# Rescheduling an attention and expert-routing kernel: sends in single steps, maxima further ahead, paced stack loads, paired first projections

## What was changed

Five things are moved. Row maxima, their split, their turn and the load into the stack all come one slot earlier within a quad's five. The sends of a batch start two slots later (slots 22 to 41 behind it, where 20 to 39 were used), one or two to a slot, the first of a slot gated by the exponentials and the second by the value products; batch 5 has a denser table, which leaves its last two sends behind the loop. Stack loads are issued in slots 8 and 13 (they were 5 and 15), each held by the exponentials. The stages behind a batch spread to slot 22, with a shorter table for the batch before the last. The projections of batch 1 run in pairs on two PSUM banks. Some start-up steps (gates, bias) go to other slots.

```diff
@@ tables
-    ... store=(1, 4, 7, 10), stack=(5, 15),
-    onT=(2, 3), op=(4, 5), x1=(4, 5), x1_store=(11,), xs=(10,), ...
-    h2T=(9, 10), lg=(11,), route=(12, 13, 13, 14, 14, 15, 15, 16, 16, 17, 18, 18), cnt=(18,), key=(19,), zero=(3,),
+    ... store=(1, 4, 7, 10), stack=(8, 13),
+BEHIND_IT = dict(... h2T=(9, 10), lg=(11,), route=(12, 12, 13, 14, 14, 15, 16, 17, 17, 18, 21, 22), cnt=(19,), key=(20,))
+LAST_BUT_ONE = dict(... h2T=(8, 9), lg=(10,), route=(11, 11, 12, 12, 13, 13, 14, 15, 15, 16, 17, 18), cnt=(18,), key=(19,))
 SECOND = dict(
-    ... proj=(5, 7, 9, 11), sub=(6, 7, 8, 9, 10, 11, 12, 13), part=(5, 6, 7, 7, 8, 9, 9, 10, 11, 11, 12, 13),
-    store=(8, 10, 12, 14), stack=(11, 15), v=(13, 14, 15),
+    ... proj=(5, 5, 8, 8), sub=(6, 6, 7, 7, 9, 9, 10, 10), part=(5, 5, 6, 6, 7, 7, 8, 8, 9, 9, 10, 10),
+    store=(8, 8, 11, 11), stack=(9, 14), v=(11, 12, 13),
 )
@@ sends
-SEND = {20: 1, 21: 1, 22: 1, 23: 1, 24: 1, 25: 2, 26: 3, 27: 2, 28: 2, 29: 1, 30: 2, 31: 2, 32: 2, 33: 1, 34: 1,
-        35: 2, 36: 2, 37: 1, 38: 2, 39: 2}
+TWO_SENDS = (3, 4, 5, 7, 9, 10, 12, 13, 14, 16, 18, 19)
+SENDS = {slot: 1 + (slot % SLOTS in TWO_SENDS) for slot in range(22, 42)}
+SENDS_OF[B - 3] = {slot: 2 if slot < 34 else 1 for slot in range(22, 42)}
+SENDS_OF[B - 2] = {}
+SENDS_OF[B - 1] = {}
+            def send_some(bt, rows, now, slot):
+                for n, i in enumerate(rows):
+                    if n == 0:
+                        after(pool, "exp", now, 2 * slot)
+                    else:
+                        after(pool, "pv", now, 2 * slot)
+                    send(bt, i)
@@ maxima, one slot further ahead
-        FILLS = {4: [0, 1], 0: [2, 3], 1: [4, 5], 2: [6, 7], 3: []}
+        FILLS = {3: [0, 1], 4: [2, 3], 0: [4, 5], 1: [6, 7], 2: []}
-            q = g + 1 + (u == U - 1)
+            q = g + 1 + (u >= U - 2)
@@ scalar: load of the turned maxima
-                    if u == 3 and (g < QUADS - 1 or nxt):
+                    if u == 2 and (g < QUADS - 1 or nxt):
                         take_mT(*((now, g + 1) if g < QUADS - 1 else (nxt, 0)))
@@ tensor
-                    if u == 3 and ahead[0]:
+                    if u == 2 and ahead[0]:
                         turn_m(*ahead)
@@ vector
-                    if u == 2 and ahead[0]:
+                    if u == 1 and ahead[0]:
                         split_m(*ahead)
@@ stack loads
                     for bt, k in steps("stack", now, slot):
+                        after(sp, "exp", now, 2 * slot)
                         load_stack(bt, k)
@@ projections of batch 1 on two banks
+        def stage(bt, j):
+            return bC if bt.b == 1 and j % 2 else bA
```

More of the change, by code:

```diff
@@ L74, with in_turn @@
     load_x=(-14,), stats=(-11, -10), a_rstd=(-9,), a_norm=(-6,), a_mod=(-9,), hT=(-4, -3), proj=(-2, 1, 4, 7),
-    sub=(-1, 0, 2, 3, 5, 6, 8, 9), part=(-2, -1, 0, 1, 2, 3, 4, 5, 6, 7, 8, 9), store=(1, 4, 7, 10), stack=(5, 15),
-    v=(10, 12, 13),
+    sub=(-1, 0, 2, 3, 5, 6, 8, 9), part=(-2, -1, 0, 1, 2, 3, 4, 5, 6, 7, 8, 9), store=(1, 4, 7, 10), stack=(8, 13),
+    v=(10, 12, 13), zero=(3,),
+)
+BEHIND_IT = dict(
     onT=(2, 3), op=(4, 5), x1=(4, 5), x1_store=(11,), xs=(10,), stats2=(4, 5), c_rstd=(5, 6), xhat=(6, 7), norm2=(7, 8),
-    h2T=(9, 10), lg=(11,), route=(12, 13, 13, 14, 14, 15, 15, 16, 16, 17, 18, 18), cnt=(18,), key=(19,), zero=(3,),
+    h2T=(9, 10), lg=(11,), route=(12, 12, 13, 14, 14, 15, 16, 17, 17, 18, 21, 22), cnt=(19,), key=(20,),
+)
+LAST_BUT_ONE = dict(
+    onT=(2, 3), op=(4, 5), x1=(4, 5), x1_store=(9,), xs=(8,), stats2=(4, 5), c_rstd=(4, 5), xhat=(5, 6), norm2=(6, 7),
+    h2T=(8, 9), lg=(10,), route=(11, 11, 12, 12, 13, 13, 14, 15, 15, 16, 17, 18), cnt=(18,), key=(19,),
 )
 SECOND = dict(
-    load_x=(0,), stats=(0, 0), a_rstd=(1,), a_norm=(2,), a_mod=(1,), hT=(3, 4), proj=(5, 7, 9, 11),
-    sub=(6, 7, 8, 9, 10, 11, 12, 13), part=(5, 6, 7, 7, 8, 9, 9, 10, 11, 11, 12, 13), store=(8, 10, 12, 14),
-    stack=(11, 15), v=(13, 14, 15),
-)
+    load_x=(0,), stats=(0, 0), a_rstd=(1,), a_norm=(2,), a_mod=(1,), hT=(3, 4), proj=(5, 5, 8, 8),
+    sub=(6, 6, 7, 7, 9, 9, 10, 10), part=(5, 5, 6, 6, 7, 7, 8, 8, 9, 9, 10, 10), store=(8, 8, 11, 11),
+    stack=(9, 14), v=(11, 12, 13),
+)
+def in_turn(bt, n, per):
+    if bt.b > 1:
+        return divmod(n, per)
+    half, r = divmod(n, 2 * per)
+    k, j = divmod(r, 2)
+    return 2 * half + j, k
 def steps(name, now, slot):
@@ L101, in at, with behind, sends @@
     return [k for k, s in enumerate(AT[name]) if s == slot]
-SEND = {20: 1, 21: 1, 22: 1, 23: 1, 24: 1, 25: 2, 26: 3, 27: 2, 28: 2, 29: 1, 30: 2, 31: 2, 32: 2, 33: 1, 34: 1,
-        35: 2, 36: 2, 37: 1, 38: 2, 39: 2}
-assert sum(SEND.values()) == T * K
-SENT_BEFORE = {slot: sum(n for s, n in SEND.items() if s < slot) for slot in SEND}
+def behind(name, now, slot):
+    for b, where in ((now.b - 2, slot + SLOTS), (now.b - 1, slot)):
+        table = BEHIND_IT if b < B - 2 else LAST_BUT_ONE
+        for k, s in enumerate(table[name] if b >= 0 else ()):
+            if s == where:
+                yield batch(b), k
+TWO_SENDS = (3, 4, 5, 7, 9, 10, 12, 13, 14, 16, 18, 19)
+SENDS = {slot: 1 + (slot % SLOTS in TWO_SENDS) for slot in range(22, 42)}
+assert sum(SENDS.values()) == T * K
+SENDS_OF = [SENDS] * B
+SENDS_OF[B - 3] = {slot: 2 if slot < 34 else 1 for slot in range(22, 42)}
+SENDS_OF[B - 2] = {}
+SENDS_OF[B - 1] = {}
+def sends(now, slot):
+    for b, where in ((now.b - 3, slot + 2 * SLOTS), (now.b - 2, slot + SLOTS), (now.b - 1, slot)):
+        if b >= 0 and where in SENDS_OF[b]:
+            first = sum(n for s, n in SENDS_OF[b].items() if s < where)
+            yield batch(b), range(first, min(first + SENDS_OF[b][where], T * K))
 HALVES = (slice(0, T // 2), slice(T // 2, T))
@@ L170, in part_made @@
         def part_made(eng, bt, j, k):
-            order = 6 * (j // 2) + 2 * k + j % 2 if bt.b == 0 else 3 * j + k
+            order = 6 * (j // 2) + 2 * k + j % 2 if bt.b <= 1 else 3 * j + k
             after(eng, "part", bt, order + 1)
@@ L355, in sub_no @@
         def sub_no(bt, j, k):
-            return (4 * (j // 2) + 2 * k + j % 2 if bt.b == 0 else 2 * j + k) + 1
+            return (4 * (j // 2) + 2 * k + j % 2 if bt.b <= 1 else 2 * j + k) + 1
+        def stage(bt, j):
+            return bC if bt.b == 1 and j % 2 else bA
         def load_side(eng, bt, half, which):
@@ L464, in body @@
                         load_x(bt)
-                    if not prev and slot == 5:
+                    if not prev and slot == 13:
                         store_mod()
@@ L476, in body @@
                         zero_acc(now)
-                    for _ in at("x1_store", slot) if prev else []:
-                        store_x1(prev)
+                    for bt, _ in behind("x1_store", now, slot):
+                        store_x1(bt)
                     if not nxt and slot >= 1:
@@ L641, in body @@
                         a_rstd(bt)
[L642 to L646, removed]
+                    for bt, half in behind("c_rstd", now, slot):
+                        c_rstd(bt, half)
+                    for bt, rows in sends(now, slot):
+                        send_some(bt, rows, now, slot)
             a_rstd(batch(0))
@@ L684, in _ @@
             pre = batch(B - 2)
-            for i in range(10):
+            for bt, _ in ((batch(b), 0) for b in range(B - 3, B - 2)):
+                for i in range(sum(n for s, n in SENDS_OF[bt.b].items() if s < 2 * SLOTS), T * K):
+                    send(bt, i)
+            sent_before = sum(SENDS_OF[B - 2].values())
+            for i in range(sent_before, sent_before + 10):
                 send(pre, i)
@@ L688, in _ @@
                 c_rstd(last, half)
-            for i in range(10, T * K):
+            for i in range(sent_before + 10, T * K):
                 send(pre, i)
@@ L774, in c_onT @@
                 after(act, "op", bt, 0)
+                if bt.b == 0:
+                    act.wait_ge(s_mod_st, 48)
                 sc_.activation(onT[:, k, :], bank[:, :], ACT.Copy).then_inc(sems["onT"], 1)
@@ L814, in body @@
                     for bt, n in steps("part", now, slot):
-                        a_part(bt, *divmod(n, 3))
+                        j, k = in_turn(bt, n, 3)
+                        a_part(bt, j, k, stage(bt, j))
                     for bt, j in steps("v", now, slot):
                         a_v(bt, j)
[L818 to L825, removed]
+                    for bt, k in behind("onT", now, slot):
+                        c_onT(bt, k)
+                    for bt, half in behind("xhat", now, slot):
+                        c_xhat(bt, half)
+                    for bt, k in behind("h2T", now, slot):
+                        c_h2T(bt, k)
+                    for bt, _ in behind("lg", now, slot):
+                        c_ex(bt)
             a_norm(batch(0))
@@ L936, in a_proj @@
                     after(pe, "hT", bt, C)
+                elif bt.b == 1:
+                    if j == 1:
```

(43 more changed lines are left out.)

## The computation

```python
mod = (silu(c) @ wmod).reshape(8, 6, 1, -1); sa, ca, ga, sb, cb, gb = ...   # ga, gb kept at least 0.25 in size
h = layernorm(x) * (1 + ca) + sa
qkv = h @ w_qkv + b_qkv
attn = softmax(q @ k.T * SCALE + band_mask)          # abs(query - key) <= 64
x = x + ga * ((attn @ v) @ w_out + b_out)
h = layernorm(x) * (1 + cb) + sb
scores = sigmoid(h @ gate_w.T)                        # 64 experts in 8 groups, best 4 groups, best 8 experts
buf[e, pos] = h[token]                                # pos = running count of the expert, up to 256
y = (silu(buf @ w_gate) * (buf @ w_up)) @ w_down      # for each expert
x = x + gb * (sum over the 8 experts of y * weight)
```

## Baseline

| what | value |
|---|---|
| time, median of 3 (lowest to highest) | 977.35 us (973.05 to 979.97) |
| the profiled execution's own time | 975.49 us |
| its span | 973.7 us |
| busy: PE, VectorE, ScalarE, GpSimd | 718.8, 509.1, 405.3, 506.1 us |
| granted TensorE clock, mean | 0.884 |

### Profiler output for the unedited kernel

The page is one execution under the profiler, slowest core; times in us unless marked ns, Lnnn a source line. Parts: engine busy times, 40 slices in busy tenths (PEclk is TensorE's granted clock), DMA queues, the critical chain, the costliest instruction groups (busy, mean ns, idle before and its releaser), DMA issues.

```text
span 973.7 us, 15479 instructions
## 1 busy us (share of the span) xinstructions
PE 718.8 (74%) x4788; PEld 474.6 (49%) x4816; DVE 509.1 (52%) x1976; ACT 405.3 (42%) x883; POOL 506.1 (52%) x514
## 2 busy tenths in 40 slices
PE   5668989898897998998997983200999898888200
PEld 3334555455455555555554542200888777676100
DVE  3166348868767867778678784600222222222038
ACT  3235655556455564655553541000444343433100
POOL 5010001047446446465374577775588888887630
PEclk9879999999899998998997997555999999999655
DMA  8683787467367356345352669201999998898878
GB/s 305 188 307 110 272 315 235 151 199 260 114 219 250 137 181 228 126 164 178 125 176 83 198 199 291 67 27 45 244 287 263 271 221 161 155 169 179 215 216 334
DMA packets 165262, 191.47 MB, mean 197 GB/s; under 512 B 21753, under 2 KB 146709, under 8 KB 165180
## 3 DMA queue, kind: packets, MB, share of 16 engines
q1 hardware_dynamic: 128764, 134.14, 42.8%
q0 software_dynamic: 30720, 38.03, 19.0%
q10 hardware_dynamic: 5696, 18.30, 5.0%
HBM read 100.64 MB, written 110.67 MB: 217 GB/s over the span
## 4 chain that ended last, share of the span: by engine, by line
PE 38%; DVE 19%; DMA 15%; POOL 12%; issue 10%; ACT 4%; ACTq 1%; POOLq 0%; SPq 0%; DVEq 0%
DMA acc_d<-ys,xg 8%; POOL acc_d L696 7%; DMA Qs<-MT 5%; PE stageA L941 5%; POOL slots_d L623 5%; PE outT L1017 4%; DVE junk L1247 4%; PE scores L975 4%; PE scoresT L997 4%; PE stageA L957 3%; PE scoresT L1190 3%; PE scoresT L1001 3%; PE stageC L1076 2%; PE stageC L1058 1%; ACT parts L739 1%
## 5 line engine op out<-in xcount | busy, mean ns | idle before, releaser
L623 POOL DMA_INDIRECT slots_d<-H,dest x256 | 259.5, 1014 | 176.4 <-ACT PT L757 83.5
L1247 DVE CUSTOM_DVE_ANT_0 junk<-scores,mask 128x256 bf16<-128x256 f32 x512 | 187.9, 420 | 100.3 <-PE scores L975 99.2
L696 POOL DMA_INDIRECT acc_d<-ys,xg x128 | 198.0, 1547 | 60.6 <-issue 31.4
L757 ACT ACTIVATE PT<-scoresT 128x512 f32<-128x512 f32 (+1 forms) x320 | 154.6, 511 | 98.5 <-PE scoresT L1001 92.9
L1190 PE MATMUL scoresT<-xgT,wgu 128*128 128x256 f32 x512 | 127.2, 392 | 23.1 <-ACT xgT L859 22.8
L997 PE MATMUL scoresT<-mask,identb 128*128 128x512 bf16 (+1 forms) x320 | 114.2, 357 | 33.3 <-DMA Qs<-MT 31.1
L1190 PEld LDWEIGHTS scoresT<-xgT,wgu 128*128 128x128 f32 x512 | 95.8, 193 | 47.8 <-ACT xgT L859 35.0
L1001 PE MATMUL scoresT<-Qs,Ks 98*128 98x256 bf16 (+1 forms) x640 | 115.1, 263 | 0.0
L975 PE MATMUL scores<-Ks,Qs 96*128 96x256 bf16 x512 | 105.0, 289 | 8.8 <-DVE mrowmax L1247 8.5
L1017 PE MATMUL outT<-PT,Va 128*32 128x256 f32 (+1 forms) x1280 | 91.0, 357 | 5.5 <-ACT PT L757 1.4
L1001 PEld LDWEIGHTS scoresT<-Qs,Ks 98*128 98x128 bf16 x640 | 65.7, 103 | 40.5 <-issue 10.6
(11 more groups left out here) (220 smaller groups left out, 1095.8 us busy)
## 6 DMA issues: line engine op xcount, KB each, us to landing
xg<-slots_d SPq DMA_DIRECT2D x64, 324.0 KB, 4.3
slots_d<-blank ACTq DMA_DIRECT2D x26, 648.0 KB, 4.6
parts_d<-parts SPq DMA_DIRECT2D x32, 384.0 KB, 2.6
Qs<-parts_d SPq DMA_DIRECT2D x96, 128.0 KB
Ks<-parts_d SPq DMA_DIRECT2D x90, 128.0 KB
acc_d<-zero SPq DMA_DIRECT2D x32, 272.0 KB, 3.9
wgu<-L_ffn_w_gate_dram SPq DMA_DIRECT2D x64, 128.0 KB, 3.4
wgu<-L_ffn_w_up_dram SPq DMA_DIRECT2D x64, 128.0 KB, 3.6
```

The lines of the kernel that those rows point to most:

```text
L623: pool.indirect_dma_start(out=slots_d[:, :], in_=H2[bt.par][:, t, :], in_offset=None, out_offset=bass.IndirectOffsetOnAxis(ap=dest[bt.par] ...
L696: pool.indirect_dma_start(out=acc_d[ACC[e]][:, :], in_=ys[e % NY][:, h, :], in_offset=None, out_offset=bass.IndirectOffsetOnAxis(ap=xg[e % ...
L757: sc_.activation(PT[m % NPT][:, :, 0:w], src, ACT.Exp).then_inc(sems["exp"], 1)
L1247: ins = v.tensor_tensor_reduce(out=junk[:, i, :], in0=bS[n % 2][:, i * 2 * P:(i + 1) * 2 * P], in1=mask[:, edge, :], scale=1.0, scalar=TAK ...
```

## Forecast, written ahead of the run

TensorE was taken to set the pace in the attention, losing most to waits for the turned maxima. The sum was 977.35 - 23 (those waits) - 3 (VectorE waits) + 2 (start) = 953 us, range 941 to 969 us.

## On the chip

The kernel now needs 4.2% less time.

The changed kernel took 934.03 us (median of 10 runs, 930.07 to 938.8), the kernel before 975.8 us in the same session (969.95 to 985.7). The ratio is 0.9577, with a 95% interval of 0.9545 to 0.961: 4.2% faster, about 41 us.

What follows compares the result with a forecast made beforehand.

Steps and rivals of the forecast that it cites:

- The load of the turned maxima: In the attention, TensorE's largest loss: nine waits, 28.5 us in all; one more slot was to remove 23 us.
- What a wait costs: TensorE's waits in the attention, counted at their own length: 28.5 us for the maxima load, about 3.2 us each.
- The waits for VectorE get 3 us smaller: In the attention, waits for split maxima (7.9 us) and free score banks (6.3 us) lose 3 us through thinner-spread routing.
- One more slot of maxima before the loop costs 2 us at the start: At the start, one more slot of maxima made before the loop adds about 2 us.
- The paired projections of batch 1 get nothing: In batch 1, paired projections only move work inside one batch, so they were given no gain.
- The stack loads, paced behind a maxima load, help it: In the attention, stack loads issued just behind a maxima load instead of across it; no separate size given.
- Sends, last batch, experts and tail are unchanged: Sends, last batch's routing, experts and tail keep their work and begin earlier by the same amount.
- The way to the other side: In the attention, a half stack from slot 8 lands 5 us late in seven batches: 35 us lost, 988 us total.

## Afterwards

### Why the prediction was wrong

I predicted 953 us (941 to 969). Measured were 934.03 us: the direction was right, the gain, 41 us in place of 24 us, was not.

The main cause of the measured outcome is that TensorE in the attention stopped losing time in stalls and then ran at its full clock nearly throughout (from 64 us to the end only the windows of 4 us at 512, 516 and 536 us show less than 1.00): in the traces its idle time there fell by 25.6 us and its busy time, for the same matmuls, by 19.3 us, while the granted clock of the attention rose from 0.94 to 0.99. Two parts of the change are needed for it, since taking either away brings waits and a lower clock back: row maxima one slot further ahead (without it the changed kernel took 952.6 us, at a clock of 0.96) and the routing behind a batch spread over more slots (with the old slots 954.2 us, at 0.96). A third, the paired projections of batch 1, gives 5 to 8 us (941.3 us without it). No run has the spread alone, and none puts back the start-up steps (gates, bias) that were moved, or the new gates of the sends; and the runs that move the maxima also move the normalisation of the output across the routing in VectorE's list, which is not told apart from them.

- **The load of the turned maxima (the DMA that writes a quad's negated row maxima into the query stack) is what TensorE waits for most: right.** It was put at 28.5 us of which 23 would go; 28.3 us went. With the maxima ahead as the only change this wait fell to 0.3 us.
- **What a wait costs: this is the step that failed.** The sum priced each wait at its own length. Its idle time came out well, 24 us forecast and 25.6 us measured, partly by luck: more waits went (for the load and for ScalarE's parts of the projections, 36.4 us) and others came (10.8 us). What it lacked was the price of the clock. Behind a stall of 5.15 us the granted clock stood at 0.50, and a pair of matmuls took 0.42 us in place of 0.28 us. That part was left out, and it is 19.3 us of 44.9 us. Putting eight stalls of 8.4 us into the changed kernel took the clock of the attention from 0.99 to 0.91, raised TensorE's busy time by 26.8 us, some 7 us of it more complete records, and took the kernel to 998.8 us. The rows needed lay in the page of before: behind its start the attention had an 8 in three slices of the clock line and a 7 in a fourth.
- **The waits for VectorE get 3 us smaller: wrong in sign.** The turn of the maxima waited 7.9 us for their split before and waits 13.8 us for the normalised output now; the score banks stayed at 6.3 and 6.4 us. But spreading the routing, named as the reason, is worth far more than 3 us: with the maxima ahead and nothing else, these two waits came to 28.7 us, the clock stayed at 0.95, and the kernel took 962.4 us, only 1% less. With the routing's slots put back into the changed kernel they were 29.7 us against 20.2 us, and 17.6 us of the gain were lost (0.9757 - 0.9577, of 976 us).
- **One more slot of maxima before the loop costs 2 us at the start: right in sign, and half the size.** The attention begins 1.0 us later (57.3 us, 56.3 us before).
- **The paired projections of batch 1 get nothing: wrong.** Without them the first batch took 63.1 us in place of 54.7 us.
- **The stack loads, paced behind a maxima load, help it: true, but not needed.** Paced alone, in the kernel before, they brought 0.8%; putting the loads back into their old slots in the changed kernel costs nothing that shows (935.1 us).
- **Sends, last batch, experts and tail are unchanged: right.** The attention is 44.9 us shorter and the span 45.4 us. With the routing's slots already back, the sends made no difference that shows: 952.4 us with the old ones, 954.2 us with the new.
- **The way to the other side, a half stack (half of the loads of a batch's queries and keys) that lands late and costs 35 us: did not come.** The changed kernel has no such wait; without the pairing there is one of 3.1 us.

The parts do not add up one by one. The maxima ahead are worth 0.96% alone and 2.2% on top of the rest (0.9799 - 0.9577), because each cure alone leaves another wait behind it. A good part of the clock's share goes when either of the two is taken away: with the routing's slots put back TensorE's busy time in the attention was 15.2 us higher than in the changed kernel and its idle time 5.8 us; with the maxima put back the busy time was 16.6 us higher (462.96 us from 56.7 to 558.4 us), though by estimate some 9 us of that are 35 more matmuls in the records at 0.25 us each.

### What to carry to other kernels

Price a stall of TensorE at its length and at what the slower clock takes behind it, and read the clock line of the stage before the sum is made. When the load with the longest wait is given a slot more, ask which engine's queue stands next behind it: here the lead paid in full only once the routing no longer stood packed in VectorE's queue. A start-up batch with fewer stages can still be the one with the most to gain, so give it its own row in the sum.

### What the runs showed of the hardware

A stall of TensorE that waits for a DMA brings the granted clock down to 0.50 before it ends (5.15 us, at 314 us in the kernel before), and the matmuls behind it take half as long again (0.42 us in place of 0.28 us).

The clock also fell where no single wait was long. With the routing's slots put back no wait of PE from 60 to 560 us is longer than 1.8 us, and yet the clock falls in several stretches, here (windows of 4 us):

```profile
244.00:248.00 4.00, 3.09 (x30) 1.36 (x30) 3.86 (x21) 2.12 (x6) 2.40 (x3) 1.00 0.20 71
248.00:252.00 4.00, 3.75 (x20) 2.42 (x21) 2.54 (x15) 1.66 (x3) 1.12 (x2) 0.55 0.79 287
252.00:256.00 4.00, 4.00 (x10) 1.39 (x9) 0.78 (x4) 0.76 (x2) 0.37 (x1) 0.60 0.51 194
```

From 228 to 250 us TensorE had five short waits for VectorE, 4.4 us in all, and then the clock was at 0.55 and 0.60 although it was busy nearly all the time. The page "TensorE: Matmul & The Clock Gate" of the Trainium skill (section "A second HAM failure mode: psum-queue depth-cycling") tells of another kernel, bf16 matmuls of 512 columns that cycle through PSUM banks, where short idle times between groups of matmuls bring the clock down. Whether it is that here stays open: the changed kernel was busy for only 2.33 us of the 4 us from 324 us on, with one wait of 1.7 us in it, and its clock stayed at 1.00, and no run took such short waits away one at a time.
